# The low part of each pair of attention heads made on VectorE and not on GpSimd

## The diff under test

The subtraction that makes the low part of the joined pair i-2 goes from GpSimd's step to VectorE's, behind the other low parts of the step and ahead of the weight casts. VectorE's wait for that low part before it joins another pair goes away, since both are now its own work, in order.

```diff
--- before.py
+++ after.py
@@ -569,12 +569,6 @@
             def both(ap):
                 return ap.unsqueeze(1).to_broadcast([P, ST, D])
 
-            def lo_of_pair(i):
-                pool.wait_ge(o_hi, i + 1)
-                wait(pool, out_done, i - 3)
-                pool.tensor_tensor(OT[1][:, i % 4, :], joined[:, i % 2, :], OT[0][:, i % 4, :].bitcast(F32),
-                                   ALU.subtract).then_inc(o_lo, 1)
-
             def norm_input(u):
                 pool.wait_ge(xstat_ready, u + 1)
                 norm_rows(0, rows[u % RING], rows[u % RING]).then_inc(qrow_ready, 1)
@@ -698,8 +692,6 @@
                 if i + 1 < NPAIR:
                     normalise(i + 1, 0)
                     normalise(i + 1, 1)
-                if i >= 2:
-                    lo_of_pair(i - 2)
                 split_late(i)
                 if p == 0:
                     residual(u)
@@ -711,8 +703,6 @@
                     norm_output(u - 1)
                 if p == 5 and u >= 1:
                     affine_output(u - 1)
-            lo_of_pair(NPAIR - 2)
-            lo_of_pair(NPAIR - 1)
             for i in range(NPAIR, NPAIR + 4):
                 split_late(i)
             bias_rows(0)
@@ -1250,11 +1240,16 @@
             def join_pair(i):
 
                 dve.wait_ge(cross_ready, i + 1)
-                wait(dve, o_lo, i - 1)
                 for h in range(2):
                     last = dve.tensor_tensor(joined[h * DH:(h + 1) * DH, i % 2, :], ps_pv[0:DH, h * S:(h + 1) * S], cross[:, h, :], ALU.add)
                 last.then_inc(joined_ready, 1)
 
+
+            def lo_of_pair(i):
+
+                dve.wait_ge(o_hi, i + 1)
+                dve.tensor_tensor(OT[1][:, i % 4, :], joined[:, i % 2, :], OT[0][:, i % 4, :].bitcast(F32),
+                                  ALU.subtract).then_inc(o_lo, 1)
 
             def residual_sum(u):
                 dve.wait_ge(out_done, PAIRS * (u + 1))
@@ -1415,6 +1410,8 @@
                 extra = extra_event(i)
                 if extra is not None:
                     lo_of_bank(extra)
+                if i >= 2:
+                    lo_of_pair(i - 2)
                 late_hi_pieces(i)
                 if i == 2 * PAIRS:
                     dve.wait_ge(wg_split, 1)
@@ -1426,8 +1423,10 @@
                 if p == 1 and u + 1 < B:
                     input_stats(u + 1)
             join_pair(NPAIR - 2)
+            lo_of_pair(NPAIR - 2)
             late_hi_pieces(NPAIR + 1)
             join_pair(NPAIR - 1)
+            lo_of_pair(NPAIR - 1)
             lo_of_hidden(0)
             residual_sum(NTURN - 1)
             late_hi_pieces(NPAIR + 3)
```

## The computation

```python
def attention(x, ctx, mask, wq, wk, wv, wo, bo):
    q = (x @ wq).reshape(b, n, H, DH).transpose(0, 2, 1, 3)
    k = (ctx @ wk).reshape(b, j, H, DH).transpose(0, 2, 1, 3)
    v = (ctx @ wv).reshape(b, j, H, DH).transpose(0, 2, 1, 3)
    sim = jnp.einsum('bhid,bhjd->bhij', q, k) * SCALE
    sim = jnp.where(mask[:, None, None, :], neg, sim)
    attn = jax.nn.softmax(sim, axis=-1)
    out = jnp.einsum('bhij,bhjd->bhid', attn, v)
    out = out.transpose(0, 2, 1, 3).reshape(b, n, INNER)
    return out @ wo + bo
...
a = attention(x, x, tgt_mask, sa_wq, sa_wk, sa_wv, sa_wo, sa_bo)
x = layernorm(x + a, ln1_g, ln1_b)
a = attention(x, enc_output, src_mask, ca_wq, ca_wk, ca_wv, ca_wo, ca_bo)
x = layernorm(x + a, ln2_g, ln2_b)
```

## The kernel as it stood

| | before |
|---|---|
| time, median of 3 runs | 1329.08 us (1328.32 to 1329.21) |
| profiled execution: its time, its span | 1329.32 us, 1327.6 us |
| TensorE busy (matmul) | 1290.1 us, 97% |
| VectorE busy | 1005.8 us, 76% |
| ScalarE busy | 886.5 us, 67% |
| GpSimd busy | 621.1 us, 47% |
| chain that ended last | TensorE 81%, VectorE 6%, GpSimd 5%, ScalarE 4% |

### Profiler output for the unedited kernel

How to read it: one execution, slowest core, us unless ns; L and a number is a source line. 1 busy time by engine, 2 the same in 40 slices (tenths; PEclk the granted TensorE clock), 3 DMA queues, 4 the chain that set the end, 5 groups by cost and what they waited for, 6 DMA issues and landing times.

```text
span 1327.6 us, 32332 instructions
## 1 busy us (share of the span) xinstructions
PE 1290.1 (97%) x11086; PEld 1242.2 (94%) x11086; DVE 1005.8 (76%) x2739; ACT 886.5 (67%) x2276; POOL 621.1 (47%) x1041
## 2 busy tenths in 40 slices
PE   4999999999999999999999989999999999999998
PEld 4899999999989999999999979999999999999998
DVE  4888888888898898888888975445457777777754
ACT  3788888887877887888888865442246565665632
POOL 3756656666687654655655787773410000000040
PEclk8999999999999999999999989999999999999999
DMA  6070000000000004000000101100325666666521
GB/s 182 2 259 18 10 9 17 18 2 18 25 1 26 26 9 176 26 25 2 25 26 2 34 25 33 41 25 1 131 97 194 206 207 202 196 192 220 175 77 60
DMA packets 65184, 100.26 MB, mean 76 GB/s; under 512 B 4736, under 2 KB 53504, under 8 KB 65024
## 3 DMA queue, kind: packets, MB, share of 16 engines
q1 hardware_dynamic: 63488, 94.00, 21.6%
q0 software_dynamic: 1536, 4.20, 1.0%
HBM read 81.93 MB, written 16.25 MB: 74 GB/s over the span
## 4 chain that ended last, share of the span: by engine, by line
PE 81%; DVE 6%; POOL 5%; ACT 4%; issue 3%; DMA 0%; DVEq 0%; ACTq 0%; POOLq 0%
PE ps_pj L47 9%; PE ps_pj L48 9%; PE ps_pj L49 9%; PE ps_t L808 8%; PE ps_s L798 7%; PE ps_pv L821 7%; PE ps_s L47 5%; PE ps_s L49 4%; PE ps_s L48 4%; PE ps_aux L49 4%; PE ps_aux L48 4%; PE ps_aux L47 4%; ACT probs L1038 3%; PE ps_pv L49 2%; PE ps_pv L48 2%
## 5 line engine op out<-in xcount | busy, mean ns | idle before, releaser
L556 POOL TENSOR_SCALAR probs<-probs,inv 128x256 f32<-128x256 f32 x512 | 237.5, 482 | 231.4 <-DVE inv L1243 230.8
L1038 ACT ACTIVATE probs<-scores,nb 128x256 f32<-128x256 f32 x512 | 253.7, 497 | 14.7 <-DVE nb L1233 14.5
L1045 ACT ACTIVATE probs_t_hi<-ps_t 128x512 fp32r<-128x512 f32 x256 | 150.8, 589 | 122.4 <-PE ps_t L808 122.4
L1233 DVE CUSTOM_DVE_ANT_0 scores<-ps_s,maskf 128x256 f32<-128x256 f32 x512 | 186.9, 420 | 53.9 <-PE ps_s L798 50.8
L1105 ACT ACTIVATE gelu<-ps_pj 128x512 f32<-128x512 f32 x92 | 55.0, 598 | 189.3 <-PE ps_pj L49 189.3
L1247 DVE TENSOR_TENSOR probs_t_lo<-ps_t,probs_t_hi 128x512 fp32r<-128x512 f32 x256 | 173.1, 676 | 2.4 <-ACT probs_t_hi L1045 2.1
L1297 DVE TENSOR_TENSOR ps_s<-ps_s,gelu 128x512 f32<-128x512 f32 x92 | 64.4, 699 | 126.6 <-PE ps_s L49 126.5
L684 POOL DMA_INDIRECT found<-slot_out,position x16 | 15.4, 960 | 307.9 <-DMA slot_out<-hin 303.4
L808 PE MATMUL ps_t<-ident,probs 128*128 128x128 f32 x1024 | 143.7, 284 | 15.4 <-POOL probs L556 15.4
L808 PEld LDWEIGHTS ps_t<-ident,probs 128*128 128x128 f32 x1024 | 111.6, 143 | 34.4 <-POOL probs L556 17.9
L47 PE MATMUL ps_pj<-xq_hi,wq_lo 128*128 128x256 f32 x448 | 139.0, 310 | 1.4 <-DVE xq_lo L1219 1.4
(11 more groups left out here) (226 smaller groups left out, 4670.0 us busy)
## 6 DMA issues: line engine op xcount, KB each, us to landing
raw<-in_L_ffn_W SPq DMA_DIRECT2D x45, 1024.0 KB, 5.0
slot_rows<-hin SPq DMA_DIRECT2D x5, 768.0 KB, 8.6
xin<-slot_rows SPq DMA_DIRECT2D x15, 256.0 KB, 6.2
slot_out<-hin SPq DMA_DIRECT2D x15, 256.0 KB, 6.0
rows<-in_x SPq DMA_DIRECT2D x8, 256.0 KB, 2.7
after_self<-rows SPq DMA_DIRECT2D x8, 256.0 KB, 2.1
rows<-after_self SPq DMA_DIRECT2D x8, 256.0 KB, 2.7
cin<-in_ctx SPq DMA_DIRECT2D x8, 256.0 KB, 3.1
```

Of the source, the lines that this page charges most:

```text
L556: last = pool.tensor_scalar(PR[:, h, t, :], PR[:, h, t, :], inv[:, h, t:t + 1], 1.0, ALU.mult, ALU.mult)
L1038: last = act.activation(PR[:, h, t, :], SM[:, h, t, :], ACT.Exp, bias=nb[:, h, t:t + 1], scale=-1.0, accum_out=sums[:, h, t:t + 1])
L1045: act.activation(flat(PT[0][:, i % 2, h, :, :]), ps_t[h][:, :], ACT.Copy).then_inc(t_hi, 1)
L1233: last = dve.tensor_tensor_reduce(SM[:, h, t, :], ps_s[h][:, t * S:(t + 1) * S], maskf[:, i // PAIRS % 2, :], -SCALE, -LOWEST, ALU.add, AL ...
```

## Forecast, written ahead of the run

TensorE was taken to set the attention stage's pace, with VectorE close behind and in places already setting a step's end. Terms: 5.5 + 2 + 4 + 1 - 1 = 11.5 us slower, so 1340 us, range 1333 to 1347.

## Timing with the edit

New time over old: 1.0033, so close to no change.

The changed kernel takes 1333.21 us (median of 10 runs, 1331.42 to 1335.15), the kernel before 1328.86 us beside it (11 runs, 1326.75 to 1331.94). The ratio is 1.0033, 95% interval 1.0023 to 1.0043: 4.4 us slower.

The account below looks back on a forecast made before the run.

Parts of the forecast that it names:

- VectorE's load: 128 subtractions moved from GpSimd to VectorE: about 0.35 us of VectorE per step, 45 us in all.
- the first steps: Attention's first steps, with weight casts too, were to lose 1 us.
- light steps: In steps that end with VectorE waiting 1.06 us for the next scores, that wait was to take the added 0.35 us up.
- three heavy steps in a row: Statistics, residual sum, value or row split: gather 1.05 us; lose 0.8 us per first-layer turn (5.5), 0.3 per second-layer (2).
- the steps around the two exchanges: Some six steps on each side of both weight exchanges, VectorE nearly always busy, pay nearly 0.35 us each, 4 us together.
- GpSimd's relief: GpSimd, freed of the subtractions, gives back 0.7 less 0.35 us per step around the weight exchanges, little beyond: 1 us in all.

## Review

### Why the prediction had the right sign and over twice the size

**Main cause.** The change made the kernel 4.4 us slower (1333.21 us against 1328.86, ratio 1.0033, interval 1.0023 to 1.0043) because it put 128 subtractions on VectorE, which around the steps with layer statistics had no margin or little. A turn is eight steps, p = 0 to 7, one pair of heads each. Before the change the low part of q and k, which VectorE makes, ended the step with p = 2 in the first layer (TensorE's scores began 0.05 us behind it), and in that with p = 4 it came 0.31 us ahead of them. With VectorE making the subtractions only in the four steps of each turn with p = 1 to 4, where the statistics and the residual sum lie, the kernel took 1333.81 us, the whole loss. With VectorE making them only in the other four steps it took 1328.01 us, none of it. The forecast named this mechanism; it said 1340 us, range 1333 to 1347, and the measured time lies at the lower edge. What failed is the size of VectorE's load, put at 12.5 us: 7.5 in the turns, 4 around the weight exchanges, 1 in the first steps. The traces show 4.1 us in twelve of the fourteen turns, about 1.2 around the exchanges at an equal clock, and 0.3 at the start. The sections below take the terms one by one.

**That light steps take the load up: right.** VectorE's idle time ahead of its maxima, 53.9 us in all before, fell to 11.9 us, and the steps without statistics kept their 5.76 us. That it was a margin, and not a cheap instruction, the second dose shows: with the subtraction made twice the kernel took 1377.63 us, 44 us more.

**That three heavy steps in a row gather 1.05 us and 0.8 us of it is lost in each turn of the first layer: too large.** Measured are 0.22 to 0.85 us, 3.3 us in six turns, against 5.5 us forecast for seven; in the second layer 0.11 to 0.14 us, 0.75 us in six turns, against 2 us for seven. The forecast let each of the three steps pass its load on. The first does: VectorE began its maxima 0.37 us later (2.15 us behind TensorE's scores instead of 1.78), and the step grew by 0.37 us. The other two do not.

The middle step, that of the residual sum (p = 2), catches up. Behind it VectorE began its maxima 1.28 us after TensorE's scores before the change (235.93 against 234.65), as early as in a light step, where scores are only then ready (224.23 against 222.96, 1.27 us, there with a marked wait). The residual sum had ended at 235.79: a short wait that no row marks. After the change VectorE is 1.39 us behind there (239.27 against 237.88), so 0.11 us of 0.35 is passed on. Before, then after:

```profile
235.11 0.68 DVE L1263 TENSOR_TENSOR rows<-ps_aux,rows 128x512 f32<-128x512 f32 x1
235.93 0.42 DVE L1233 CUSTOM_DVE_ANT_0 scores<-ps_s,maskf 128x256 f32<-128x256 f32 x1
```

```profile
238.67 0.68 DVE L1258 TENSOR_TENSOR rows<-ps_aux,rows 128x512 f32<-128x512 f32 x1
239.27 0.42 DVE L1223 CUSTOM_DVE_ANT_0 scores<-ps_s,maskf 128x256 f32<-128x256 f32 x1
```

Behind the third (p = 3, statistics) VectorE starts 0.44 us later than before (2.22 us behind the scores instead of 1.78), but the step that follows, p = 4, was longer than a light one for TensorE's own sake: four transposes of rows are in it, it took 6.18 us, and the low part of q and k lay ready at 246.29, 0.31 us ahead of the scores. Only 0.19 us was lost (6.37 against 6.18). Before, then after:

```profile
245.12 0.60 PE L759 MATMUL ps_pj<-ident,rows 128*128 128x128 f32 x4
245.60 0.69 DVE L1215 TENSOR_TENSOR qk_lo<-ps_pj,qk_hi 128x512 fp32r<-128x512 f32 x1
246.60 0.39 PE L798 MATMUL ps_s<-qk_hi,qk_lo 64*128 64x256 f32 x2
```

```profile
249.27 0.69 DVE L1205 TENSOR_TENSOR qk_lo<-ps_pj,qk_hi 128x512 fp32r<-128x512 f32 x1
250.02 0.39 PE L788 MATMUL ps_s<-qk_hi,qk_lo 64*128 64x256 f32 x2
```

**That the steps around the two exchanges pay nearly the full 0.35 us, 4 us in all, less 1 us of GpSimd's relief: too large.** The first exchange cost 0.08 us, the four steps behind it 0.43, the last six steps 0.45, and the stretch behind the last scores gave back 0.20: 0.8 us against 3 forecast. In the first exchange some of this is luck of the clock, which fell to 0.70 in one 4 us window in the profiled execution before and stayed at 1.00 in the one after: with the subtraction moved only in the steps p = 0 and 5 to 7 it stayed up too, and the 12 steps took 0.45 us less than before. Without that luck it is about 1.2 us. A part of what remains was not in the forecast at all: GpSimd's subtraction used to hold up VectorE's weight casts. Before, at the first exchange:

```profile
375.36 0.74 POOL L575 TENSOR_TENSOR heads_t_lo<-joined,heads_t_hi 128x256 fp32r<-128x256 f32 x1 [0.70 <-ACT heads_t_hi L1054]
375.61 0.77 DVE L1205 CAST wq_hi<-stage 128x512 fp32r<-128x512 f32 x1
```

After, the same step:

```profile
380.19 0.42 DVE L1251 TENSOR_TENSOR heads_t_lo<-joined,heads_t_hi 128x256 fp32r<-128x256 f32 x1
380.53 0.42 DVE L1195 CAST wq_hi<-stage 128x512 fp32r<-128x512 f32 x1
```

The cast went from 0.77 to 0.42 us, as much as VectorE's new subtraction adds. Over the kernel the weight casts took 26.3 us before (7.2, 6.6, 6.3 and 6.2 for the four weights) and 20.1 us after. This was read from the two traces; no run isolated what it is worth in the kernel's time.

**That GpSimd's relief gives back 1 us: right for the turns, too small elsewhere.** With the subtraction made by neither engine (its low part left out of the output product) the turns took what they took before, and the kernel 1324.64 us, 3.7 us less. In its profiled execution, 5.7 us shorter in span, 2.6 us lay behind the last scores and 1.4 us in the first exchange. Behind the last scores a wait of 2.95 us left the clock at 2.4 GHz, and one of 3.44 us, in the kernel before, was followed by 1.2 GHz. The changed kernel shortened that wait only to 3.13 us and got none of this. Measured against the kernel without the subtraction, VectorE's load costs about 8 us, of which GpSimd's relief gives back 3.7: the forecast had 12.5 and 1, so both terms erred in the same direction. How this would split if the load were added first stays open. With GpSimd making a subtraction of its own beside VectorE's, moved to where the two do not meet, the turns were those of the changed kernel, which shows again that GpSimd's load does not matter there; the kernel took 1341.91 us, with the added time in the first exchange and behind the last scores.

**That VectorE's load is 45 us: too small as a sum, harmless in effect.** It is 71.8 us of busy time (mean 561 ns), since 32 of the 128 instructions took over 0.47 us, each beside one of GpSimd's. Most of those meetings fall in steps with room to spare, such as the row addition in the first step of a turn, where one subtraction took 1.27 us. With both engines made to meet in nearly every step the kernel took 1347.05 us.

**The first steps, forecast at 1 us: too large.** The profiled executions differ by 1.61 us in the first nine steps, but about 1.3 us of it comes from the time at which the clock came back (granted 1.00 against 0.68 from 36 to 40 us). Beside the kernel with the subtraction moved only in the steps p = 0 and 5 to 7, whose clock came back as late, the changed kernel took 0.28 us more there.

### What to carry to other kernels

An engine off the critical path has margin only step by step: before moving work onto it, list for each step of a period how far behind the pacing engine it starts, and place the load in the steps that end in a wait, since the half of the load put there was free and the other half cost everything. When summing a backlog over steps, look for the step that silently catches up, and for the one that the pacing engine fills by itself; compare each start with the earliest start seen, not with a marked wait. Work between GpSimd and VectorE isn't a plain exchange of times: count which instructions of the two, with all operands in SBUF, will meet before and after.

### What the runs showed of the hardware

A subtraction of VectorE with both inputs in SBUF, 0.42 us by itself, ended 0.27 to 0.29 us after an elementwise instruction of GpSimd over SBUF that had started before it and was still under way, however long that was: 1.27 us against GpSimd's 1.28, and 0.54 against its 0.74. A cast from SBUF to SBUF was held too (0.77 us against 0.42). Placing GpSimd's instruction under VectorE's PSUM-reading maxima left both at their usual time (medians 416 and 742 ns). The Trainium skill, in "SBUF — State Buffer", section "Who interferes with whom", says that a VectorE instruction with two SBUF inputs contends with a GpSimd instruction that reads SBUF and that issue order decides who blocks. The traces here agree: in each of these meetings GpSimd's instruction had started first, and VectorE's was not done before it. Since VectorE's ended less than its own 0.42 us behind, it did part of its work, or of what the profile counts as its time, while it was held.

The granted clock differed between the profiled kernels at three places (the start, the first exchange, the end of attention). At the start two kernels whose work is the same up to there differ by 1.35 us in one step (8.54 against 7.19); a fall in the first exchange cost about 0.45 us. So two profiles of nearly the same kernel can differ by over a microsecond in a stretch that the change does not touch.
